# Order of the first softplus and of the first history zeros where a Mamba part follows routed experts

### Which function is being tuned?

```python
x = x + 0.5 * ffn(layernorm(x))                  # 8 experts, top 2, hidden 512
# the Mamba block, on u = rmsnorm(layernorm(x)) * prenorm_w:
zxbcdt = einsum('bld,ed->ble', u, in_proj_w)
z, xBC, dt = zxbcdt[..., :256], zxbcdt[..., 256:768], zxbcdt[..., 768:]
xpad = pad(xBC, ((0, 0), (3, 0), (0, 0)))        # three zeros of history
xBC = silu(sum(conv_w[:, k] * xpad[:, k:k + l, :] for k in range(4)) + conv_b)
dt = softplus(dt + dt_bias)
L = exp(segsum(A * dt))                          # per chunk, with A = -exp(A_log)
...
x = x + mamba_and_mlp(layernorm(x))
x = x + 0.5 * ffn(layernorm(x))
```

### What does the change do?

Three things move; no operation is added or dropped but one wait of VectorE for its own zeros.

- The three zeros ahead of UT[0] are set by VectorE just before the first quad's norm, four pairs before the end of the third group, instead of in step -1 behind the wait for the stores.
- For quad 0, ScalarE's `exp_a` stands ahead of the channel copies `xr`, and VectorE's `steps_r` ahead of its first convolution block. For all other quads both stay.
- GpSimd's constants CO and the wait for the last expert rows move from ahead of `softplus_a(0)` to between it and `softplus_b(0)`.

```diff
             def softplus_b(k, u):
+                if k == 0:
+                    hold(rows_ready, PAIR0[GROUPS])
+                    for i in range(4):
+                        own.mark(pool.memset(CO[0][:, i:i + 1], 2.0 / (4 * i + 3)))
+                        own.mark(pool.memset(CO[1][:, i:i + 1], 2.0 / (4 * i + 1)))
                 hold(m_rd, k + 1)
...
                 if f == 0:
                     pool.wait_ge(m_set, 1)
-                    pool.wait_ge(rows_ready, PAIR0[GROUPS])
-                    for i in range(4):
-                        own.mark(pool.memset(CO[0][:, i:i + 1], 2.0 / (4 * i + 3)))
-                        own.mark(pool.memset(CO[1][:, i:i + 1], 2.0 / (4 * i + 1)))
...
+                if n == 0:
+                    exp_a(0)
                 if ahead:
                     xr(n, v, 0)
                     xr(n, v, 1)
...
-                if ahead:
+                if ahead and n > 0:
                     exp_a(n)
...
                     if c == GROUPS - 1 and i == PAIRS[c] - 4:
+                        dve.memset(UT[0][:, 0:3], 0.0).then_inc(m_hist, 1)
                         norm_both(0)
...
                     dve.memset(SQ, 0.0)
-                    dve.memset(UT[0][:, 0:3], 0.0).then_inc(m_hist, 1)
-                    dve.wait_ge(m_hist, 1)
...
+                if n == 0:
+                    steps_r(0)
                 if ahead:
                     conv(n, v, 0)
...
-                if ahead:
+                if ahead and n > 0:
                     steps_r(n)
```

### What did one profiled run look like?

The page is one execution under the profiler, slowest core; times in us unless marked ns, Lnnn a source line. Parts: engine busy times, 40 slices in busy tenths (PEclk is TensorE's granted clock), DMA queues, the critical chain, the costliest instruction groups (busy, mean ns, idle before and its releaser), DMA issues. The chain is left out here.

```text
span 1428.0 us, 32306 instructions
## 1 busy us (share of the span) xinstructions
PE 1273.4 (89%) x8731; PEld 1073.1 (75%) x8732; DVE 986.3 (69%) x3045; ACT 842.4 (59%) x2127; POOL 760.9 (53%) x1111
## 2 busy tenths in 40 slices
PE   4499999999778899899999999989888999999990
PEld 4499999999655566666667777666666899999990
DVE  7744554677577788898888778898645746445664
ACT  4355666666555555665667766656464566666660
POOL 0776657274155655565444334337571373677765
PEclk9999999999988899999999999999999999999995
DMA  9553334343100000000000000001111243443445
GB/s 344 228 173 107 104 110 120 88 124 105 31 16 16 16 11 8 14 16 2 1 1 1 2 1 1 1 1 40 52 45 43 82 120 89 113 123 118 121 107 166
DMA packets 119333, 101.97 MB, mean 71 GB/s; under 512 B 13600, under 2 KB 107808, under 8 KB 118688
## 3 DMA queue, kind: packets, MB, share of 16 engines
q1 hardware_dynamic: 102816, 66.82, 15.4%
q0 software_dynamic: 16384, 33.59, 7.8%
HBM read 49.50 MB, written 50.86 MB: 70 GB/s over the span
## 5 line engine op out<-in xcount | busy, mean ns | idle before, releaser
L458 POOL DMA_INDIRECT xs<-arena,pos x256 | 247.4, 966 | 166.3 <-DVE pos L1626 90.2
L470 POOL DMA_INDIRECT arena<-ys,pos x256 | 246.3, 962 | 146.4 <-issue 76.0
L1120 PE MATMUL bank<-arena 128*128 128x128 f32 x2432 | 298.6, 276 | 2.5 <-ACT arena L727 2.5
L1145 PE MATMUL bank<-W,arena 128*128 x2432 | 297.9, 276 | 1.7 <-DVE arena L1694 1.7
L1120 PEld LDWEIGHTS bank<-arena 128*128 128x128 f32 x2432 | 285.4, 193 | 3.8 <-ACT arena L727 3.8
L1145 PEld LDWEIGHTS bank<-W,arena 128*128 128x128 f32 x2432 | 285.0, 193 | 2.0 <-issue 1.9
L1694 DVE TENSOR_SCALAR arena<-bank,arena 128x128 f32<-128x128 f32 x608 | 171.2, 344 | 143.6 <-PE bank L1120 103.7
L736 ACT ACTIVATE arena<-W 128x516 f32 x304 | 177.2, 641 | 66.9 <-ACT arena L742 31.3
L742 ACT ACTIVATE arena<-bank,arena 128x128 f32<-128x128 f32 x608 | 172.5, 374 | 1.3 <-PE bank L1120 1.3
L727 ACT ACTIVATE arena<-bank 128x256 f32<-128x256 f32 (+1 forms) x152 | 62.1, 408 | 160.8 <-PE bank L1104 125.6
L1714 DVE TENSOR_TENSOR arena<-bank,B 128x128 f32<-128x128 f32 x304 | 73.9, 285 | 73.3 <-PE bank L1145 67.3
(11 more groups left out here) (286 smaller groups left out, 2346.4 us busy)
## 6 DMA issues: line engine op xcount, KB each, us to landing
arena<-xs SPq DMA_DIRECT2D x152, 128.0 KB
ys<-arena SPq DMA_DIRECT2D x152, 128.0 KB
W<-w2p SPq DMA_DIRECT2D x2, 2048.0 KB, 10.7
xs<-arena SPq DMA_DIRECT2D x1, 4096.0 KB, 28.9
xs<-arena,pos POOLq DMA_INDIRECT x256, 2.2
arena<-ys,pos POOLq DMA_INDIRECT x256, 2.5
xs<-arena SPq DMA_DIRECT2D x1, 3584.0 KB, 14.0
out<-X SPq DMA_DIRECT2D x6, 512.0 KB, 6.8
```

Of the source, the lines that this page charges most:

```text
L458: pool.indirect_dma_start(out=xs[c], out_offset=bass.IndirectOffsetOnAxis(ap=pos[g][:, w, t:t + 1], axis=0), in_=xn_tile(c, t), in_offset= ...
L470: pool.indirect_dma_start(out=rows[:, w, :], out_offset=None, in_=ys[c], in_offset=bass.IndirectOffsetOnAxis(ap=pos[c % GROUPS][:, w, t:t ...
L1120: last = pe.matmul(psHid[par][a][:, h * P:(h + 1) * P], w1c[2 * r + a][:, h * P:(h + 1) * P], xT[par][:, a * P:(a + 1) * P], start=True, s ...
L1145: last = pe.matmul(psOut[par][:, a * P:(a + 1) * P], Hh[par][:, h, a * P:(a + 1) * P], W2[:, ds(e[a], 1), h, :], start=(h == 0), stop=(h = ...
```

### What were the times without the change?

| what | value |
|---|---|
| median of 3 runs | 1431.51 us (1430.77 to 1433.86) |
| profiled execution | 1429.81 us, span 1428.0 us |
| TensorE (PE) busy | 1273.4 us, 89% |
| VectorE (DVE) busy | 986.3 us, 69% |
| ScalarE (ACT) busy | 842.4 us, 59% |
| GpSimd (POOL) busy | 760.9 us, 53% |
| mean granted TensorE clock | 0.973 |

### What did the forecast say?

TensorE, busy 89% of the span, was taken as starved at the hand-over (379 to 402 us). Decay products 5 us sooner, less about 1 us taken back, kept 4 us: 1427.4 us, range 1423.5 to 1431.5.

### What happened to the run time?

Faster: a run takes 0.52% less time than it did.

| | median | runs | range |
|---|---|---|---|
| before | 1431.55 us | 6 | 1429.80 to 1433.86 |
| after | 1424.15 us | 6 | 1422.19 to 1426.85 |

The ratio is 0.9948, with a 95% interval of 0.9935 to 0.9961: 7.4 us faster by the medians. The profiled execution of after took 1426.85 us (span 1425.0 us), the slowest of its six, and that of before 1429.81 us, 1.7 us under its median. The two traces therefore differ by only 3.0 us, and 4.4 of the 7.4 us lie in how the two executions stand to their medians.

What follows compares the result with a forecast made beforehand.

Steps and rivals of the forecast that it cites:

- The releases: Hand-over to the Mamba part: with zeros early, projections start near 379.2 instead of 382.14; reciprocal near 382.2, 5.2 us sooner.
- The two paths to the decay products: Ahead of the decay products L1267: GpSimd's softplus product ready near 391, last activation about 391.1; start near 391.2.
- The constants: GpSimd between softplus' halves: the eight constants cost nothing there, since it would wait for the reciprocal.
- Softplus: GpSimd's softplus from reciprocal start to first product, 7.68 us in before; product forecast to follow at 389.9, ready near 391.
- taken back by the next quad: VectorE's moments and norms gain only about 2.8 us, so the next quad's transposes take back about 1 us.
- The clock: Granted clock 0.61 during L1267 after the idle time; a shorter gap could add one or two us, or only move the dip.
- what is kept after the start: Decay products 5 us sooner, about 1 us taken back by the next quad's transposes: 4 us kept.

### Why was the prediction right, and which terms were off?

**The cause.** The kernel became 7.4 us faster (1431.55 to 1424.15 us, ratio 0.9948, 0.9935 to 0.9961) because TensorE's first decay products of the Mamba part start 4.4 us sooner, at 391.85 instead of 396.22 us. When four multiplies were added on GpSimd in front of softplus' second half, with all of the change in place, those products started at 396.22 again, and the kernel took 0.9995 of before (0.9984 to 1.0007). The multiplies slowed VectorE's convolution as well, and with it the last silu, but an early silu is not enough for the gain: with only the zeros set early the last silu came as soon as with the whole change, to within 0.15 us, and yet the decay products started 1.3 us later, behind GpSimd, and the kernel took 0.9973 of before. So neither the projections nor the exponential are worth anything by themselves: they pay through this one start.

**The releases were right.** The prediction had the projections start near 379.2 once the zeros no longer stood behind the stores, and they start at 378.89. It had the reciprocal near 382.2, held by that wait for the stores, and it starts at 381.88. The two paths to the decay products, GpSimd's softplus and the last silu, need each other. With only the zeros set early, the reciprocal still stood behind three copies, a table load of 1.28 us and a convolution block, and came at 384.90: 3.9 us gained by the ratio, 2.7 by the medians. With the whole change but for the zeros, the silu became the last to arrive: 1.7 us gained (0.3 to 3.3). The page "ScalarE: Activation LUTs" of the Trainium skill, section "What ACT_TABLE_LOAD costs", gives 1283 ns for a load and about 1380 ns for a drain beside it. The traces agree with the load and show no gap for a drain: in after the load ran from 377.77, inside a wait, and in the kernel with only the zeros set early the load followed the copy ahead of it (which ended at 382.61) and the exponential started at 383.92, right behind the load's end (382.63 + 1.28 = 383.91).

**The constants cost nothing, but their move brings little.** The prediction said that writing the polynomial's constants between the halves of softplus would cost nothing, since GpSimd would wait for the reciprocal anyway; in after it waits 2.18 us behind the constants. With the constants alone put back ahead of softplus, the decay products came 0.6 us later and the time was 0.9951 of before, the same within the intervals.

**Softplus was sized too short.** The prediction carried over the 7.68 us from the reciprocal's start to the first decay operand; it took 8.88 (381.88 to 390.76). In before the last steps ran after VectorE's convolution had ended at 392.49; in after the same three steps ran beside it. First before, then after:

```profile
392.53 0.24 POOL L564 TENSOR_TENSOR W<-W 128x32 f32<-128x32 f32 x1
...
392.95 0.22 POOL L565 TENSOR_TENSOR arena<-W 128x16 f32<-128x16 f32 x1 [0.18 <-POOL W L564]
...
393.35 0.29 POOL L566 TENSOR_TENSOR arena<-arena,W 128x16 f32<-128x16 f32 x1 [0.18 <-POOL arena L565]
```

```profile
387.09 0.74 POOL L570 TENSOR_TENSOR W<-W 128x32 f32<-128x32 f32 x1
...
388.00 0.58 POOL L571 TENSOR_TENSOR arena<-W 128x16 f32<-128x16 f32 x1 [0.18 <-POOL W L570]
...
388.76 0.61 POOL L572 TENSOR_TENSOR arena<-arena,W 128x16 f32<-128x16 f32 x1 [0.18 <-POOL arena L571]
```

That is 0.24, 0.22 and 0.29 against 0.74, 0.58 and 0.61 us, 1.2 us in all. The reciprocal was 0.3 us earlier than forecast, and so the decay products, forecast for 391.2, came at 391.85.

**Nothing was taken back by the next quad.** The prediction took off 1 us because VectorE's norm of the next quad gains less than TensorE. It started 2.6 us sooner, about as forecast. But two things made up for that: the norm took 1.12 us instead of 1.94, since it no longer ran beside one of GpSimd's 128x512 products (in before one ran from 400.19 to 401.23), and the transposes that need it had 1.0 us of slack in before (the norm ended at 401.56, they started at 402.60). First before, then after:

```profile
399.62 1.94 DVE L1825 TENSOR_SCALAR arena<-X,mean,rs 128x128 f32<-128x128 f32 x4
...
402.60 0.64 PE L1214 MATMUL bank<-CST,arena 128*128 128x128 f32 x4
```

```profile
397.02 1.12 DVE L1830 TENSOR_SCALAR arena<-X,mean,rs 128x128 f32<-128x128 f32 x4
...
398.19 0.66 PE L1218 MATMUL bank<-CST,arena 128*128 128x128 f32 x4
```

The norms end at 398.14, 3.4 us sooner, and the transposes follow at once, 4.4 us sooner than in before: all of the lead is kept. Had the norm taken its 1.94 us again, about 0.8 us would have been given back by an estimate from these rows (398.96 for 398.14), close to the forecast; that this did not happen was not foreseen.

**The clock was named, but left out of the sum.** The prediction said that a shorter idle time of TensorE could soften the dip and add one or two us, or only move it. Both show. In the 16 us from the start of the decay products the mean granted clock was 0.90 instead of 0.76, so about 4.5 us of 2.4 GHz took the place of 1.2 GHz, and the lead grew to 6.1 us at the second quad; from 420 to 440 us it was 0.82 instead of 0.91, and the lead fell to 5.0 before it settled at 5.3. That the clock made these steps is read from one pair of traces and not tested.

**So the mechanism was right and the size was too small.** 4 us were forecast (1427.4 us), and 7.4 were measured (5.6 to 9.3), with 1424.15 inside the range of 1423.5 to 1431.5. The term that was off is what is kept after the start: forecast as 5 less 1, it was 4.4 plus about 1 at the middle of the Mamba part. The other 2 us are not shown as a mechanism, and that they fell to the fast side is luck as far as the prediction goes. The pair of traces ends only 3.0 us apart: the clock was 0.83 from 1030 to 1060 us in after and 1.00 in before. The other executions of after were up to 4.7 us faster than the traced one, and none of them has a trace that tells where. It may be that they lack that late dip, but the two other traced kernels that arrive there 2.5 us or more sooner than before have it too (0.83 each), so where the 2 us come from stays open.

### What carries over to other kernels?

Where two paths on different engines meet at one instruction, a shift of either alone gives part of the gain or little of it, so list the end of each before moving work, and predict the start of that instruction, not the idle time in front of an earlier one. A chain of tiny operations must be costed with what its neighbour engine will be doing at its new place, and a give-back at a later consumer only counts once the slack in front of that consumer is used up. To prove such a cause, delay the one instruction with all the rest in place and see whether the whole gain goes, and read in the trace what else the delay slowed.

### What did the runs show of the hardware?

Three GpSimd operations of 16 to 32 elements a partition took 0.22 to 0.29 us while VectorE was out of its convolution and 0.58 to 0.74 us beside it. It goes the other way too: two VectorE steps of 128x512 took 2.97 us beside GpSimd's 128x512 product and 1.53 us beside its small operations, and the four norm steps of 128x128 took 1.94 us beside such a product and 1.12 without one. The page "SBUF — State Buffer" of the Trainium skill, section "Who interferes with whom", says that a VectorE instruction with two SBUF inputs contends with a GpSimd instruction that reads SBUF; these convolution steps have two such inputs, and the traces agree for them.

A table load of ScalarE did not wait for the operation behind it: it ran at 377.77 us, 1.8 us ahead of its exponential, which waited for GpSimd. Placed ahead of a wait, the 1.28 us were free.

The low clock followed TensorE's idle time: in the kernel with four multiplies added on GpSimd, TensorE had no matmul at all from 388 to 396 us at a granted clock of 0.50, and 0.53 followed in the next 6 us, where the decay products ran. In after they ran in a stretch of 0.57 and the clock was back at 1.00 from 396 us on. Those windows of the delayed kernel:

```profile
388.00:396.00 8.00, 0.00 (x0) 0.00 (x0) 7.45 (x19) 3.30 (x4) 5.86 (x15) 0.50 0.00 0
396.00:402.00 6.00, 5.78 (x7) 2.25 (x8) 5.29 (x12) 1.45 (x3) 3.86 (x5) 0.53 0.00 0
```
